# A fourth load place for the raw FFN weights, and two TensorE products in place of a VectorE sum, in a fused layer kernel

## The diff under test

The load ring has four places. Three are the buffer `wf_raw`, as before; the fourth is the buffer of the raw second FFN weights `w2_raw`, which is free once PE has centered all four layers' weights, so load 3 waits for that. Each load from 4 on waits for the low parts of the load four before it. The two bias loads are issued behind load 4; before, they stood behind load 2. In the mixer, `conv_re` goes to a buffer in place of PSUM, the sum `mix` is gone, and PE multiplies each half by the centering matrix into the same state.

```diff
-LOAD_RING = 3
+LOAD_RING = 4
...
-        mix = buf("mix", [P, SEQ])
+        conv_re = buf("conv_re", [P, SEQ])
...
-        wf_raw = buf("wf_raw", [P, LOAD_RING, SPLITS, WF_PIECE])
+        wf_raw = buf("wf_raw", [P, LOAD_RING - 1, SPLITS, WF_PIECE])
...
-        z = mix[:].rearrange("p (r c) -> p r c", r=RING)
+        z = conv_re[:].rearrange("p (r c) -> p r c", r=RING)
...
-        y, conv_re = banks[:, 4, 0:SEQ], banks[:, 4, SEQ:2 * SEQ]
+        y = banks[:, 4, 0:SEQ]
...
+        shared = w2_raw[:].rearrange("p l f -> p (l f)")[:, 0:SPLITS * WF_PIECE].rearrange("p (k w) -> p k w", k=SPLITS)
+
+        def place_of(load):
+
+            r = load % LOAD_RING
+            return wf_raw[:, r] if r < LOAD_RING - 1 else shared
+
         def piece(n):
 
             load, k = divmod(n, SPLITS)
-            return wf_raw[:, load % LOAD_RING, k], slice(n * WF_PIECE, (n + 1) * WF_PIECE)
+            return place_of(load)[:, k], slice(n * WF_PIECE, (n + 1) * WF_PIECE)
...
             for n in range(LOADS):
-                if n == LOAD_RING:
+                if n == LOAD_RING - 1:
+                    sp.wait_ge(weights_done, 1 + DEPTH)
+                if n == LOAD_RING + 1:
                     sp.wait_ge(late_projected, 1)
                     for k in range(2):
                         sp.dma_start(bias[:, k], row_bias[k:k + 1].to_broadcast([P, VOC])).then_inc(bias_in, 16)
...
-                sp.dma_start(wf_raw[:, n % LOAD_RING], experts[:, n * at:(n + 1) * at].rearrange("p (k w) -> p k w", k=SPLITS)
+                sp.dma_start(place_of(n), experts[:, n * at:(n + 1) * at].rearrange("p (k w) -> p k w", k=SPLITS)
                              ).then_inc(load_in[n % LOAD_RING], 16)
...
-                for part, conv in enumerate((conv_re, conv_im[:])):
+                if one > 0:
+                    dve.wait_ge(centered[1], one)
+                for part, conv in enumerate((conv_re[:], conv_im[:])):
                     dve.wait_ge(gain_made, 2 * one + part + 1)
                     dve.tensor_tensor(conv, gain[:, part], rot[:, part, l], ALU.mult).then_inc(conv_made, 1)
-                if one > 0:
-                    dve.wait_ge(centered[1], one)
-                dve.wait_ge(conv_made, 2 * one + 2)
-                dve.tensor_tensor(mix[:], conv_re, conv_im[:], ALU.add).then_inc(mix_made, 1)
...
                 if one > 0:
                     act.wait_ge(turned_y_made, one)
-                    act.wait_ge(mix_made, one)
...
-                pe.wait_ge(mix_made, u + 1)
-                for c in range(CH):
-                    mm = pe.matmul(c_ps[u % BATCH][:, c], mix[:, c * P:(c + 1) * P], center_sc[:, u // BATCH], start=False, stop=(c == CH - 1))
+                for part, conv in enumerate((conv_re, conv_im)):
+                    pe.wait_ge(conv_made, 2 * u + part + 1)
+                    for c in range(CH):
+                        mm = pe.matmul(c_ps[u % BATCH][:, c], conv[:, c * P:(c + 1) * P], center_sc[:, u // BATCH], start=False,
+                                       stop=(part == 1 and c == CH - 1))
                 mm.then_inc(centered[1], 1)
```

More of the change, by code:

```diff
@@ L901, in layers_and_experts @@
         conv_made = sem(ctx, "conv_made")
-        mix_made = sem(ctx, "mix_made")
         copied = [sem(ctx, f"copied{n}") for n in (1, 2)]
```

## The computation

```python
def body(h, p):                                  # four layers
    y = silu(layernorm(h, l1w, l1b))
    y = sconv(y, pr + 1j * pi, lr + 1j * li)     # real part of a complex decay over the sequence
    h = h + y * scl
    y = layernorm(h, l2w, l2b)
    y = silu(einsum('blt,ft->blf', y, w1) + b1_)
    y = einsum('blf,df->bld', y, w2) + b2_
    return (h + y, None)
h = concatenate([tokens, txt], axis=1)
h = h + attn(layernorm(h))                       # the layers, then layernorm and Wout
h = h + ffn(layernorm(h))                        # base weights + top-2 of 8 low-rank experts
```

## Where the time went without the edit

| what | value |
|---|---|
| device time, median of 3 | 224.72 us |
| profiled execution, its own time | 224.86 us |
| its span on the slowest core | 223.0 us |
| PE / PE weight load busy | 184.5 us (83%) / 161.1 us (72%) |
| DVE / ACT / POOL busy | 145.3 us / 114.1 us / 128.5 us |
| from 100 to 110 us: PE busy, granted TensorE clock | 8.16 of 10 us, 1.00 |
| from 110 to 120 us: PE busy, granted TensorE clock | 8.87 of 10 us, 0.66 |
| from 120 to 130 us: PE busy, granted TensorE clock | 9.52 of 10 us, 1.00 |
| `wf_raw` loads | 8 of 708 KB, median 5.6 us from issue to landing |
| bias loads | 2 of 512 KB, median 10.7 us |

### Profiler output for the unedited kernel

How to read it: one execution, slowest core, us unless ns; L and a number is a source line. 1 busy time by engine, 2 the same in 40 slices (tenths; PEclk the granted TensorE clock), 3 DMA queues, 4 the chain that set the end, 5 groups by cost and what they waited for, 6 DMA issues and landing times.

```text
span 223.0 us, 3527 instructions; the slowest of 8 cores (220.5 to 223.0 us)
## 1 busy us (share of the span) xinstructions
PE 184.5 (83%) x1150; PEld 161.1 (72%) x1150; DVE 145.3 (65%) x329; ACT 114.1 (51%) x297; POOL 128.5 (58%) x211
## 2 busy tenths in 40 slices
PE   0053488999977959899499999998899999999994
PEld 0053387999977848689389978786678888888882
DVE  0999999898967755756356687485834654654402
ACT  2999677969663568789366877453111001001000
POOL 3867879999981459999936998746040040041000
PEclk9999569999999999999959999999999999999999
DMA  3795000000000992012462400000001101101102
GB/s 83 186 308 195 1 1 3 0 0 3 0 0 5 219 280 81 0 32 101 130 181 82 130 0 3 1 1 3 0 0 47 50 0 47 47 0 50 48 0 94
DMA packets 4386, 13.46 MB, mean 60 GB/s; under 512 B 912, under 2 KB 1296, under 8 KB 4112
## 3 DMA queue, kind: packets, MB, share of 16 engines
q1 hardware_dynamic: 4368, 13.24, 20.0%
HBM read 11.14 MB, written 2.10 MB: 59 GB/s over the span
## 4 chain that ended last, share of the span: by engine, by line
PE 39%; POOL 10%; DVE 7%; issue 5%; ACT 3%; DMA 2%; DVEq 0%; POOLq 0%; ACTq 0%
PE banks L1508 24%; POOL rotation_products L105 3%; PE banks L1480 3%; PE banks L1468 3%; POOL l_rstd L1005 2%; PE banks L1539 2%; DMA wf_raw<-in_experts 2%; POOL wf L1010 2%; PE banks L1419 2%; PE banks L1525 2%; DVE banks L1255 1%; PE banks L1423 1%; PE banks L1439 1%; POOL row L1017 1%; PE banks L1537 1%
## 5 line engine op out<-in xcount | busy, mean ns | idle before, releaser
L1508 PE MATMUL banks<-wf,x_hi 128*128 128x512 f32 x128 | 36.3, 400 | 0.0
L737 PE MATMUL k_ps<-xs,ys 128*128 128x128 f32 (+1 forms) x256 | 31.5, 284 | 5.2 <-POOL ys L382 4.4
L737 PEld LDWEIGHTS k_ps<-xs,ys 128*128 128x128 f32 x256 | 30.8, 200 | 6.0 <-issue 5.9
L1508 PEld LDWEIGHTS banks<-wf,x_hi 128*128 128x128 f32 x128 | 23.2, 189 | 5.0
L1010 POOL TENSOR_TENSOR wf<-wf_raw,wf 128x472 fp32r<-128x472 f32 x18 | 22.1, 1257 | 0.5 <-POOL rot L108 0.5
L1023 POOL TENSOR_TENSOR r_rstd<-r_ve,minus_half 128x1 f32<-128x1 f32 x4 | 2.2, 553 | 33.5 <-DVE r_ve L1192 33.5
L1508 PE MATMUL banks<-wf,x_lo 128*128 128x512 f32 x64 | 20.8, 395 | 0.0
L1468 PE MATMUL banks<-y2l,w 128*128 128x256 f32 x64 | 17.6, 422 | 3.2 <-ACT y2l L1316 2.8
L1005 POOL TENSOR_TENSOR l_rstd<-var,minus_half 128x2 f32<-128x2 f32 x18 | 12.6, 705 | 10.6 <-ACT squares L1294 10.4
L1468 PEld LDWEIGHTS banks<-y2l,w 128*128 128x128 f32 x64 | 12.3, 206 | 7.3 <-ACT y2l L1316 4.3
L1325 ACT ACTIVATE s<-banks,b_sb 128x256 f32<-128x256 f32 x32 | 14.3, 474 | 6.3 <-PE banks L1468 6.3
(11 more groups left out here) (210 smaller groups left out, 431.3 us busy)
## 6 DMA issues: line engine op xcount, KB each, us to landing
wf_raw<-in_experts SPq DMA_DIRECT2D x8, 708.0 KB, 5.6
out<-row SPq DMA_DIRECT2D x8, 256.0 KB, 2.0
row<-in_txt SPq DMA_DIRECT2D x2, 512.0 KB, 7.4
w<-in_w_t SPq DMA_DIRECT2D x1, 1024.0 KB, 11.7
w_raw<-in_w_n SPq DMA_DIRECT2D x1, 1024.0 KB, 13.5
kT<-in_row_bias SPq DMA_DIRECT2D x2, 512.0 KB, 10.7
win_sb<-in_win_n SPq DMA_DIRECT2D x1, 512.0 KB, 5.2
par<-in_tok_a SPq DMA_DIRECT2D x2, 128.0 KB, 3.5
```

Source lines behind the costliest of these rows:

```text
L737: mm = pe.matmul(to, y[:, r, part, h:h + 2].rearrange("p h b c -> p (h b c)"), x[:, r, h:h + heads].rearrange("p h b a -> p (h b a)"), sta ...
L1508: mm = pe.matmul(dst[:, half(h)], x, w, start=(start and k == 0), stop=(stop and k == 2))
```

## Forecast, written ahead of the run

The prediction took ACT's late load in step 4 as the bound, with POOL's own work the limit after it. It summed 224.7 - 4.8 (load) - 0.5 (mixer) = 219.4 us, range 217.6 to 222.6 us.

## Timing with the edit

New time over old: 0.9829, so faster.

The changed kernel takes 220.80 us (median; 220.60 to 221.15) where the kernel before took 224.72 us beside it: a ratio of 0.9829, with a 95% interval from 0.9811 to 0.9848, 3.8 us less by the ratio. One of the four executions of the kernel before, at 243.79 us, fell in a slower state and is left out. The change is clearly faster, by a little under 2%.

The account below looks back on a forecast made before the run.

Parts of the forecast that it names:

- This part of the prediction: Step 4: ACT's load waits for its place until 104.70; with a fourth place it lands near 103, before use near 106.
- this term of the forecast: Step 4: an earlier load removes the wait and gives back at most 5.22 us, POOL's idle time; taken as 4.8 us.
- the low clock: Step 4: granted clock 0.66 from 110 to 120 us, hidden matmuls 3.78 not 1.99 us; should go with the wait.
- this step of the forecast: Mixer: DVE's 0.43 us sum goes, PE's extra product of about 0.5 us is half hidden; saves 0.5 us over eight steps.
- The way to the other side: Bias loads, 1 MB, ahead of load 5 make a load late, clock falls, extra PE records cost 0.4 us: near 225.2 us.
- the band within 2%: Whole kernel's time: chance 0.30 for within 2%, against 0.66 for faster by over 2% and 0.04 for slower.

## Looking back

### Why the prediction came near, and where it missed

**The main cause: one load arrived late, and now arrives in time.** Load 4 is the fifth of the eight loads of raw weights and step 4 the fifth of the eight pipeline steps, both counted from 0; a step is timed from POOL's first reciprocal root in it to the first of the next. In step 4 ACT needs the first piece of load 4 at about 106 us. With three places the load could be issued only when POOL had made a low part in the step before, at 104.70 us on core 0; it took 4.84 us, ACT stood 3.41 us, and the two activations behind the piece, PE, DVE and then POOL all stood with it. With four places it is issued at 97.48 us and no core waits for it. The step it held up fell from 11.08 to 13.03 us over the eight cores to 8.11 to 8.14 us. The four load places alone took 220.65 us (ratio 0.9822), and the changed kernel with its loads issued as late as before took 225.11 us (ratio 1.0017). This part of the prediction was right in its mechanism.

**Its size was read from one core; this term of the forecast was too large.** The forecast took 4.8 us, from a step of 13.03 us on core 0 and POOL's 5.22 us of idle time there. That core did give 4.92 us. But it had the longest such step of the eight; the mean was 11.69 us, so the mean gain is about 3.6 us. The metric is the slowest core of each execution, which need not be the same one each time: in the profiled ones core 0 went from 223.0 to 218.5 us, while the slowest now is core 2 at 218.8 us. The load places alone are worth 1.78% of 224.62 us, 4.0 us, with an interval from 2.9 to 5.1 us; the whole change, timed more closely, gave 3.8 us (3.4 to 4.2) with the mixer's part costing some 0.2 us, which comes to the same 4.0 us. So the term was about 0.8 us too large. The other cores of the profile before show the shorter steps.

**Of the lower clock only a small part could be won back alone.** The forecast read the low clock, 0.66 on average from 110 to 120 us, as a loss on top of the wait, because the eight matmuls of the FFN's first product (its hidden matmuls) took 3.78 us where they had taken 1.99 us. PE had stood idle for 2.59 us before them, and the granted clock was 0.50 from 112 to 116 us, the lower level of 1.2 GHz. With the clock kept at 1.00 by ten spare products on PE during the wait, the kernel still took 224.06 us (ratio 0.9973), 0.6 us less: ACT then waited a second time, up to 2.30 us, for load 5. Core 4 of the kernel before shows the same without any edit. Its timeline of ACT and PE in step 4:

```profile
109.90 0.60 ACT L1303 ACTIVATE wf<-wf_raw 128x472 fp32r<-128x472 f32 x1 [2.84 <-DMA wf_raw<-in_experts]
...
111.46 1.99 PE L1468 MATMUL banks<-y2l,w 128*128 128x256 f32 x8 [2.03 <-ACT y2l L1316]
...
116.64 0.60 ACT L1303 ACTIVATE wf<-wf_raw 128x472 fp32r<-128x472 f32 x1 [1.70 <-DMA wf_raw<-in_experts]
```

There the clock stayed at 1.00 and the matmuls took 1.99 us, and the step still took 11.34 us. On core 0 the clock did cost something: load 5 was issued at 111.32 us, took 5.1 us and so landed at about 116.4 us. On cores 1 to 4, where ACT waits for it, the next root starts 1.4 us after ACT's piece begins. At full clock core 0's root would then have come at about 117.8 us, not at 118.80: about 1.0 us of its step, an estimate from these times. For the rest both loads had to come earlier, and the fourth place moves both on core 0: load 4 from 104.70 to 97.48 us and load 5 from 111.32 to 104.66 us.

**The mixer's part gives nothing; this step of the forecast failed.** It was to save 0.5 us: the sum gone from DVE, PE's extra product half hidden. Alone it took 225.22 us (ratio 1.0029), and over the eight steps it costs 0.17 us on core 0. The forecast took the sum as rarely on the path and the product as half hidden under DVE's second product; both are on the path in most steps. In a kernel that leaves the extra product out, the eight steps are 1.75 us shorter, and against the kernel with four places and the sum the missing sum is worth 1.58 us. In the even steps the two products stand between the two halves of the FFN's second product. The timeline of step 6 of the changed kernel, core 0:

```profile
126.92 0.41 DVE L1271 TENSOR_TENSOR conv_re<-banks,rot 128x256 f32<-128x256 f32 x1
...
127.25 0.41 DVE L1271 TENSOR_TENSOR conv_im<-banks,rot 128x256 f32<-128x256 f32 x1
...
127.96 0.61 PE L1445 MATMUL banks<-center_sc,conv_re 128*128 128x128 f32 x4
...
128.41 0.61 PE L1445 MATMUL banks<-center_sc,conv_im 128*128 128x128 f32 x4
...
128.86 1.06 PE L1487 MATMUL banks<-w2c,s 128*128 128x128 f32 x8
```

Both halves are made, the second at 127.66 us, before PE turns to the first at 127.96, so nothing of the product lies under DVE's work, and what stands behind it moves by 0.45 us. In odd steps PE does all of the FFN's second product first, so the first half is ready long before PE turns to it. Step 7:

```profile
134.84 1.95 PE L1487 MATMUL banks<-w2c,s 128*128 128x128 f32 x16
135.22 0.41 DVE L1271 TENSOR_TENSOR conv_re<-banks,rot 128x256 f32<-128x256 f32 x1
...
136.62 0.61 PE L1445 MATMUL banks<-center_sc,conv_re 128*128 128x128 f32 x4
...
137.07 0.61 PE L1445 MATMUL banks<-center_sc,conv_im 128*128 128x128 f32 x4
```

The first half is made at 135.63 us and its product starts at 136.62; the second half's starts 0.45 us behind it. That agrees with the Trainium skill (TensorE: Matmul & The Clock Gate, section Step-by-step: what each phase is for), by which matmuls stay in program order and only weight loads are pulled ahead. In an odd step the product itself costs little, 0 to 0.13 us, but its delay reaches POOL in the next step. POOL's roots at the start of step 6, in the changed kernel and then in the kernel with the fourth place alone:

```profile
121.62 0.70 POOL L1013 TENSOR_TENSOR l_rstd<-var,minus_half 128x2 f32<-128x2 f32 x1
122.51 0.69 POOL L1013 TENSOR_TENSOR l_rstd<-var,minus_half 128x2 f32<-128x2 f32 x1 [0.19 <-ACT squares L1300]
```

```profile
121.29 1.39 POOL L1014 TENSOR_TENSOR l_rstd<-var,minus_half 128x2 f32<-128x2 f32 x2
```

With the sum, the two roots run back to back in 1.39 us; with two products the second has to wait 0.19 us for the variance of the later state. Step 6 takes 8.32 us with the extra product, 7.74 without it, and 8.07 with the sum in its place. Only step 0 gains clearly, 9.04 to 8.80 us: there PE stood 0.42 us before the sum was made.

**The sum.** Forecast: 4.8 + 0.5 = 5.3 us. Measured: 4.0 of the load, less 0.17 of the mixer, 3.8 us, as by the ratio. The two errors, 0.8 and 0.7 us, lie on the same side, so neither hid the other. The time, 220.80 us, lies 1.4 us above the forecast of 219.4 inside its range; at 1.7% it is in the band within 2% that was given 0.30, not in the one that was given 0.66.

**The way to the other side was real but fell short.** The two bias loads, issued right behind load 4, were to make a load late again. No core waited. But it was close on core 0: load 4, issued at 97.48, took 8.2 us and landed at about 105.7, not near 103 as forecast, 0.5 us before ACT's use at 106.22.

### What to carry to other kernels

Size a ring by the time at which a place comes free plus the transfer, against the first use: here 104.70 + 4.84 us against 106 us told at once that one place was missing. Read such a wait on every core before putting a number on it, and look for the next wait behind it: a slow stretch behind a late load can cost little by itself, as far as it lies over the next wait. A sum moved to PE as a second product into the same state is free only where PE, in its program order, has nothing else to do at that time.

### What had not been expected of the hardware

The same 708 KB load took very different times on the eight cores of one execution: load 4 of the changed kernel took from 4.3 us (core 3) to 8.2 us (core 0), issued within 1 us of each other. The view of the transfers of core 0 from 97 us on, with the bias loads behind it and the load itself, KB each and us to landing:

```profile
kT<-in_row_bias SPq DMA_DIRECT2D x2, 512.0 KB, 9.3
wf_raw<-in_experts SPq DMA_DIRECT2D x1, 708.0 KB, 8.2
```

With the fourth place alone the same load took 4.1 to 7.2 us. Where the two bias loads do not stand right behind it, load 4 took 4.1 to 5.1 us (kernel before) and 4.0 to 5.7 us (changed kernel with its loads as late as before), which fits a share taken by the bias loads, but this was not tried by itself; nor was why one core's transfer takes almost twice another's. The spread of the transfer is one part of why step 4 spreads by about 2 us over the cores of the kernels that wait for the load. How long the clock stays low is another: in the kernel before, core 2 waited longer than core 0, 3.67 against 3.41 us, but its hidden matmuls took 2.94 and not 3.78 us and its step 12.09 and not 13.03 us. After the change no core waits, and step 4 agrees within 0.03 us over all eight.
